# Order of the key projections, attention transposes by channel halves, and one dequantisation on GpSimd, in an adaLN block

## What was changed

Four things are changed. In the loop, TensorE makes the keys of batch b+2 for both channel halves one after the other, and only then turns the dequantised FFN input of batch b-3; ScalarE evacuates in that order. The transposes of the attention output go over all parts of channel half 0 first and then over half 1, each with its own semaphore increment, and ScalarE waits for each half by itself; its wait for the residual x is moved behind the evacuation. The second normalisation of batch 4 on ScalarE comes after the FP8 conversion of batch 3 and the exponentials of batch 6, instead of ahead of them. And batch 3 is dequantised on GpSimd, in step 5 between the sixth and the seventh addition, instead of on VectorE after the loop.

```diff
 GpSimd, loop
                 add(b, 6)
+                if not has(b + 3):
+                    dequantise_early(b - 2)
                 add(b, 7)
                 gate_projection(b)
             modulate(pool, nc.gpsimd, LAST - 3)
 TensorE, attention_transposes
-                for i, n in enumerate(FAR[::-1] + [0]):
-                    if n == 0:
-                        pe.wait_ge(s_add, NADD * (b + 1))
-                    else:
-                        pe.wait_ge(s_pv, NO * b + n + 1)
-                    part = product_tiles(b, n)
-                    for t in range(tiles_of(n), NT):
-                        for c in range(NC):
+                pe.wait_ge(s_pv, NO * (b + 1))
+                for c in range(NC):
+                    for i, n in enumerate(FAR[::-1] + [0]):
+                        if n == 0:
+                            pe.wait_ge(s_add, NADD * (b + 1))
+                        part = product_tiles(b, n)
+                        for t in range(tiles_of(n), NT):
                             mm = nc.tensor.matmul(...)
-                mm.then_inc(s_attp, 1)
+                    mm.then_inc(s_attp, 1)
 TensorE, loop
                 if ahead:
                     k_rows(b + 2, 1)
+                    k_rows(b + 2, 0)
                 if post:
                     xd_transposes(b - 3)
-                if ahead:
-                    k_rows(b + 2, 0)
 ScalarE, evacuate_attention
-                act.wait_ge(s_attp, b + 1)
                 if b > 0:
                     act.wait_ge(s_yp, 2 * b)
-                act.wait_ge(s_xres, 16 * b + 16)
                 for c in range(NC):
+                    act.wait_ge(s_attp, NC * b + c + 1)
                     nc.scalar.activation(attnT[:, c, :], ps67[:, c, :], ...)
                 if b < LAST - 2:
                     evacuate_v(b + 2, 0)
+                act.wait_ge(s_xres, 16 * b + 16)
 ScalarE, loop
                 if ahead:
                     evacuate_k(b + 2, 1)
+                    evacuate_k(b + 2, 0)
                 if has(b - 3):
                     evacuate_xd(b - 3)
-                if ahead:
-                    evacuate_k(b + 2, 0)
...
                 copy_scores(b + 1)
                 if ahead:
                     seed_q(b + 2)
-                if not norm1:
-                    norm_after(b - 1)
 
             quantised(LAST - 4)
             exps(LAST - 1)
+            norm_after(LAST - 3)
             evacuate_v(LAST, 1)
             evacuate_xd(LAST - 4)
 VectorE, after the loop
             b = LAST - 1
             softmax_max(b)
-            scale_to_psum()
-            dequantise(LAST - 4)
             softmax_weights(b)
             pv_product(b, 0)
             pv_product(b, 1)
             qk(b, 0)
             block_maxima(LAST - 3)
             quantise(LAST - 3)
```

More of the change, by code:

```diff
@@ L265, in adaln_block @@
         s_z = sem("zq_ready")
-        s_scale = sem("block_factor_beside_scores")
         s_q8 = sem("q8_ready")
@@ L921, in summed_attention @@
                                                   is_transpose=True, skip_group_check=True)
-                mm.then_inc(s_attp, 1)
+                mm.then_inc(s_attp, NC)
             def last_product(n):
@@ L1357, in evacuate_summed @@
                 act.wait_ge(s_vm, means_of(b) + 1)
-                act.wait_ge(s_attp, b + 1)
+                act.wait_ge(s_attp, NC * (b + 1))
                 act.wait_ge(s_yp, 2 * b)
@@ L1515, in _ @@
                     evacuate_k(b + 2, 1)
+                    evacuate_k(b + 2, 0)
                 if has(b - 3):
                     evacuate_xd(b - 3)
-                if ahead:
-                    evacuate_k(b + 2, 0)
-                if has(b - 3):
                     seed_ffn(b - 3)
@@ L1747, in block_maxima @@
                 dve.wait_ge(s_post, NPOST * n - 2)
-                if 0 < b < TAIL - 1:
+                if 0 < b < TAIL - 1 or b == TAIL:
                     dve.wait_ge(s_xd, b)
@@ L1771, in invert_scales @@
                 nc.vector.reciprocal(beside_scores, kept_scale[:, :]).then_inc(s_post, 1)
-            def scale_to_psum():
-                nc.vector.tensor_copy(beside_scores, mx_scale[:, :]).then_inc(s_scale, 1)
-                dve.wait_ge(s_scale, 1)
             def shift_sixth():
@@ L1789, in dequantise @@
                 src, dst = (q8, xd) if b < LAST else (q8_last, zq_last)
-                scale = beside_scores if b == TAIL - 1 else block_scales(b)[1]
+                scale = block_scales(b)[1]
                 nc.vector.tensor_tensor(dst[:, t, :].rearrange("p t (g k) -> p (t g) k", k=BLOCK),
@@ L1848, in pv_product @@
                     if 1 < b < LAST:
-                        dve.wait_ge(s_attp, b - 1)
+                        dve.wait_ge(s_attp, NC * (b - 1))
                     dst = pv_buf[:, b % 2] if b < LAST else last_out(0)
@@ L1854, in pv_product @@
                     if b > 0:
-                        dve.wait_ge(s_attp, b)
+                        dve.wait_ge(s_attp, NC * b)
                     dst = far_buf[FAR.index(n)]
```

## The program it belongs to

```python
# x: (8, 512, 256) f32, 16 heads of 16; mask: key i - 2**k and i itself
mod = (silu(c) @ wmod).reshape(8, 6, 1, -1)
sa, ca, ga, sb, cb, gb = ...           # gates ga, gb kept at |.| >= 0.25
h = layernorm(x) * (1 + ca) + sa
q, k, v = h @ Wq.T + bq, h @ Wk.T + bk, h @ Wv.T + bv      # by heads
scores = where(mask, q k^T, 0) / sqrt(16)
x = x + ga * ((softmax(scores) @ v) @ Wo.T + bo)
h = layernorm(x) * (1 + cb) + sb
# FFN: rows of h and of the weight in blocks of 32, each divided by
# max|block| / 7.5, rounded to the FP6 E2M3 grid, multiplied back
x = x + gb * (mx6(h) @ mx6(weight).T + bias)
```

## Baseline

| | us |
|---|---|
| median of 3 runs | 281.88 |
| the profiled execution, its own time | 282.66 |
| its span in the profile | 280.8 |
| busy, VectorE | 254.6 (91%) |
| busy, TensorE matmul | 255.1 (91%) |
| busy, ScalarE | 209.8 (75%) |
| busy, GpSimd | 200.2 (71%) |

### Profiler output for the unedited kernel

One profiled execution on the slowest core, in us unless ns is written; L12 is line 12 of the kernel. 1 busy time (PEld: TensorE's weight loads), 2 busy tenths in 40 slices (PEclk: granted clock), 3 DMA queues, 4 the chain that ended last, 5 costly groups with the idle time before them and its releaser, 6 DMA issues.

```text
span 280.8 us, 4383 instructions
## 1 busy us (share of the span) xinstructions
PE 255.1 (91%) x1356; PEld 161.7 (58%) x1356; DVE 254.6 (91%) x323; ACT 209.8 (75%) x564; POOL 200.2 (71%) x152
## 2 busy tenths in 40 slices
PE   6999996899999998988999899989998988997885
PEld 1754553258636742664558554774557755895664
DVE  3699799999999999999979996999979999999980
ACT  2377887876787995698969987998776676676753
POOL 6201439794976599989997899889999899935100
PEclk9999999999999999999999999999999899999999
DMA  7752986695784599247943597039822875640006
GB/s 222 189 197 76 321 282 198 215 348 187 217 289 150 164 281 295 74 162 244 341 144 96 195 362 247 16 90 368 261 94 84 265 222 178 218 145 14 0 3 224
DMA packets 54387, 53.90 MB, mean 192 GB/s; under 512 B 4095, under 2 KB 52813, under 8 KB 54365
## 3 DMA queue, kind: packets, MB, share of 16 engines
q1 hardware_dynamic: 54364, 53.63, 59.8%
HBM read 44.89 MB, written 8.72 MB: 191 GB/s over the span
## 4 chain that ended last, share of the span: by engine, by line
DVE 33%; PE 27%; ACT 16%; POOL 12%; issue 8%; DMA 2%; SPq 0%; DVEq 0%; POOLq 0%; ACTq 0%
POOL pv_buf L677 8%; DVE prod L1736 8%; DVE pv_buf L1869 6%; PE ps L1089 6%; PE ps L958 5%; ACT x_norm L1196 4%; DVE prod L1869 4%; DVE prod L1725 3%; PE ps L838 3%; PE ps L901 3%; PE ps L856 2%; DMA pv_buf<-in_L_wmod 2%; POOL x_norm L385 2%; ACT x L1239 2%; ACT ps L1342 1%
## 5 line engine op out<-in xcount | busy, mean ns | idle before, releaser
L677 POOL TENSOR_TENSOR pv_buf<-pv_buf 128x1024 f32<-128x1024 f32 x48 | 113.7, 2369 | 10.4 <-DVE pv_buf L1869 6.4
L1736 DVE TENSOR_TENSOR prod<-ps,kT 128x1024 f32<-128x1024 f32 (+4 forms) x70 | 75.0, 1106 | 0.0
L1869 DVE TENSOR_TENSOR pv_buf<-v_shift,ps 128x1024 f32<-128x1024 f32 x49 | 59.0, 1209 | 0.0
L856 PE MATMUL ps<-wT,h_cen 128*128 128x256 f32 x128 | 29.9, 379 | 0.0
L827 PE MATMUL ps<-hT,wT 128*128 128x512 f32 x64 | 29.6, 595 | 0.3 <-ACT hT L1285 0.2
L838 PE MATMUL ps<-hT,wT 128*128 128x512 f32 x64 | 29.4, 599 | 0.0
L1010 PE MATMUL ps<-wo_g,w_raw 128*128 128x256 f32 x112 | 28.1, 397 | 0.0
L856 PEld LDWEIGHTS ps<-wT,h_cen 128*128 128x128 f32 x128 | 23.9, 190 | 6.4 <-issue 3.8
L958 PE MATMUL ps<-prod,sel_sum 128*32 128x512 f32 x208 | 25.0, 598 | 0.6 <-DVE prod L1725 0.3
L1010 PEld LDWEIGHTS ps<-wo_g,w_raw 128*128 128x128 f32 x112 | 22.3, 199 | 4.0 <-issue 0.3
L658 POOL TENSOR_TENSOR rstd<-var,minus_half 128x4 f32<-128x4 f32 x8 | 8.1, 1015 | 22.2 <-ACT var L1223 21.0
(11 more groups left out here) (218 smaller groups left out, 570.1 us busy)
## 6 DMA issues: line engine op xcount, KB each, us to landing
v_shift<-v_rows SPq DMA_DIRECT2D x56, 512.0 KB, 5.6
x_in<-in_L_attn_x SPq DMA_DIRECT2D x8, 512.0 KB, 3.8
v_rows<-v_base SPq DMA_DIRECT2D x8, 512.0 KB, 2.9
x_res<-in_L_attn_x SPq DMA_DIRECT2D x8, 512.0 KB, 6.1
out_x<-outb SPq DMA_DIRECT2D x5, 512.0 KB, 3.8
rows_mod<-mod_rows SPq DMA_DIRECT2D x7, 256.0 KB, 5.3
x<-in_L_wmod SPq DMA_DIRECT2D x1, 1024.0 KB, 8.3
row_ga<-mod_rows SPq DMA_DIRECT2D x8, 128.0 KB, 3.5
```

What stands on the lines that cost most here:

```text
L677: nc.gpsimd.tensor_tensor(dst, dst, ring(b, n)[:, t:NT, :], ALU.add).then_inc(s_add, 1)
L856: mm = nc.tensor.matmul(ps23[:, k2, col:col + D], h_cen[:, k, P * t:P * t + P], wT[:, 2, k, :], start=(t % 2 == 0 and k == 0), stop=(t % 2 ...
L1736: nc.vector.tensor_tensor(prod[:, n, :, o:L], ps01[:, :, o:L], kT[:, b % 2, :, 0:L - o], ALU.mult).then_inc(s_prod, 1)
L1869: nc.vector.tensor_tensor(dst[:, at, :].rearrange("p t (h e) -> p t h e", e=DH), v_n.rearrange("p t (h e) -> p t h e", e=DH), weights, ALU ...
```

## On the chip

New time over old: 0.9967, so close to no change.

| | before | after |
|---|---|---|
| median of 20 runs each, us | 282.13 (281.5 to 283.81) | 281.57 (280.42 to 282.28) |
| ratio after / before | | 0.9967, 95% interval 0.9954 to 0.998 |
| the profiled execution, its own time, us | 282.66 | 282.01 |
| its span, us | 280.8 | 280.3 |

A forecast was written before the change was run, and what follows sets the result against it. Four engines were taken to bind in turn in steps 3 to 5 and just behind them. The sum was 281.88 - 2.2 + 1.9 - 0.6 = 281.0 us, with a range of 279.3 to 282.9 us.

The forecast's parts named there:

- The keys fill an idle time on the chain: Steps 3 and 4: second key projection runs in TensorE's idle time; VectorE gains 2.2 us, GpSimd nearly as much.
- The dequantisation holds up batch 4's modulation: Step 5, GpSimd: batch 3's dequantisation adds 1.91 us ahead of batch 4's modulation, which ends at about 215.5 us.
- VectorE's freed time is lost in a new wait: Batch 4's block maxima: VectorE waits for GpSimd, losing nearly all it won; only 0.3 us is left.
- The halves, and shorter waits near the end: Attention by halves lets ScalarE start a little sooner; with shorter waits near the end, 0.6 us gained.
- TensorE no longer close to binding behind the loop: Behind the loop: TensorE, released early for batch 3's FFN, is ahead and not close to binding; no size given.

## Review

### Why the prediction came out as it did

The forecast was 0.9 us faster than 281.88 us, and 0.9 us were measured by the ratio (0.6 by the medians). The main cause of the result is a gain of about 2.7 us, most of which was given back in a new wait of VectorE for GpSimd. With only the keys of both channel halves put ahead of the FFN input's transposes, the kernel took 0.9903 of the time before (279.88 us). With only batch 3's codes made sooner and its dequantisation moved to GpSimd, it took 1.0064 of it (284.36 us). The product of the two is 0.9966, and the ratio of the whole change 0.9967. The price of the move is GpSimd's time: with batch 3 dequantised on VectorE again and all else as changed, the kernel took 0.99 of the time before (279.72 us).

- **The keys fill an idle time on the chain.** Forecast: 1.1 us in each of steps 3 and 4, so 2.2 in all for VectorE, and nearly as much for GpSimd. The mechanism is right, the size was low. TensorE's whole 1.30 us before the FFN input's transposes went, and VectorE's waits for the scores fell from 1.88 to 0.56 us and from 2.21 to 0.87. Counted from the start of batch 0's softmax, which comes at a different time in each trace, VectorE was 2.66 us ahead at the softmax of batch 6. GpSimd followed in full: with only the keys put first, its modulation of batch 4 ended 2.60 us sooner. The idle time in TensorE's row, 1.30 us a step, was a better estimate than 1.1.
- **The dequantisation holds up batch 4's modulation.** Forecast: 1.9 us on GpSimd ahead of it, its end at 215.5 us. It ended at 215.76 us, in a trace that ran 0.85 us late from the setup on, so at 214.9 us on the clock of the trace before. The dequantisation took 1.91 us, as batch 4's had. It moved the modulation's end by 1.71 us when it was moved alone, and cost 1.63 us beside the other changes; where the other 0.2 to 0.3 us went is open. There was a little slack as well: before, VectorE took the maxima 0.25 us after GpSimd was done, which the forecast called no slack, so with the move alone VectorE's maxima came 1.50 us later and not 1.9.
- **VectorE's freed time is lost in a new wait.** Forecast so, and found: in the changed kernel VectorE waits 3.47 us for GpSimd. The forecast freed VectorE of 1.6 us of waiting and of the multiplication (1.2 us), but left out that the weights of batch 6 then wait 0.87 us for ScalarE's exponentials: with the move alone VectorE came to the modulation 1.85 us sooner. As GpSimd set the pace there, this cost nothing. Between 204 and 216 us GpSimd is busy for 11.92 of 12 us, VectorE for 7.52.
- **The halves, and shorter waits near the end: 0.6 us.** This is the term that was wrong. With both channel halves of the attention transposed together again the kernel took 0.996 of the time before, no more than with them apart: the halves shorten a wait of TensorE from 1.23 to 0.57 us, and TensorE has slack there. For the waits near the end the traces show 0.25 us at most: the changed kernel is 1.08 us ahead at batch 4's maxima and 1.33 us at its last result. All four partial kernels show the same 0.21 to 0.25 us, whatever they change, so even these are not shown to come from the change.
- **TensorE no longer close to binding behind the loop.** Forecast as an effect of batch 3's early release. In the changed kernel the wait of 0.18 us for the scores of batch 7 is gone, and TensorE itself waits there for VectorE's products (0.58 and 0.68 us). That the early release did this is not shown: in the trace of the kernel before TensorE's clock had fallen just ahead of this stretch (0.72 from 214 to 220 us), and the wait of 0.18 us is also gone with only the keys put first.

The sum by the traces is 2.66 - 1.58 = 1.08 us at batch 4's maxima, where 1.58 is what is lost since the softmax of batch 6, and 1.33 us at the last result. The forecast's was 2.2 - 1.9 + 0.6 = 0.9. The keys' term was 0.46 us too low, the move's took off 0.32 us too much, and the last term was at least 0.35 us too high. These errors cancel in part, so the closeness of the total is partly luck. The timed runs allow a gain of 0.6 to 1.3 us (the interval of the ratio).

The Trainium skill, "Perfetto Trace Analysis", section Optimizing Scalar/DVE Operations, says that with a saturated VectorE it may make sense to move work to ScalarE or even to GpSimd, and warns that it might not help because GpSimd and VectorE share a read port. It did not help in this case. What the runs show as the loss is that GpSimd had no free time ahead of batch 4's modulation (11.70 of 12 us busy before, 11.92 after); nothing here shows the port as its cause.

The Trainium skill, "GPSIMD Engine Reference", section Engine selection, puts GpSimd at about half of VectorE's speed for operations of two inputs. Batch 3's dequantisation took 1.22 us on VectorE before and 1.91 us on GpSimd after, a factor of 1.57, so GpSimd lost less here. The two are not quite the same work: VectorE read the scales from PSUM, GpSimd from SBUF.

### What to carry to other kernels

An engine with 71% of busy time over the span, as GpSimd here, can be the one that binds in a stretch: look at its timeline between its last wait and the result that others wait for. Here no idle time lay in it: of the 1.91 us put there 1.71 came out at its end, and what was taken off VectorE turned into a wait. Where an in-order engine idles before an instruction while a later one has its inputs, try to swap them: the idle time (1.30 us a step here) was a good estimate of the gain, as the chain ran on from there. And measure the parts of a change one by one even if the whole is faster: here one part alone gives 2.7 us and another costs 1.8, so the kernel with only the keys put first is the better one. Whether GpSimd could dequantise batch 3 behind the modulation was not tried.

### What the runs showed of the hardware that was not expected

The softmax of batch 0 starts between 31.11 and 32.87 us in the six profiled executions, on unchanged code. Between the kernel before and the kernel after, the difference arises in VectorE's setup waits for TensorE. These 1.8 us are twice the effect that was measured, so these single traces are compared from a common event on.

TensorE's granted clock fell in some executions and not in others. The first place is around the projection of batch 5. The engines' busy time and the clock from 214 to 220 us, with only the keys put first and in the kernel after:

```profile
core 0: us, PE busy (x) PEld busy (x) DVE busy (x) ACT busy (x) POOL busy (x), PEclk, DMA share, GB/s
...
214.00:220.00 6.00, 6.00 (x21) 4.69 (x21) 5.90 (x8) 3.39 (x11) 5.00 (x3) 0.72 0.68 182
```

```profile
214.00:220.00 6.00, 5.63 (x27) 4.42 (x25) 4.10 (x6) 2.53 (x9) 5.29 (x3) 1.00 0.44 86
```

The granted clock is 0.72 there with only the keys put first (a mean of 1.2 GHz and 2.4 GHz), and 1.00 in the kernel after. By the timelines, not shown here, the eight matmuls of one half of that projection took 1.89 us at full clock, 2.75 us with only the keys put first and 3.57 us in the kernel before, where the clock was 0.72 as well. In both TensorE had just idled for 1.20 us. But with batch 3's move alone it had idled for 1.20 us too, and the clock stayed at 1.00, so the idle time by itself does not explain the fall. This fall cost little: with only the keys put first VectorE's last result stands at 237.28 us after batch 0's softmax, and at 237.15 in the changed kernel with batch 3 dequantised on VectorE, whose clock stayed at 1.00 there.

The second place is near the end, and there the fall did cost time. With only the keys put first, the clock from 260 to 262 us and the sixteen matmuls of the FFN that begin there, and then the same matmuls in the kernel before:

```profile
core 0: us, PE busy (x) PEld busy (x) DVE busy (x) ACT busy (x) POOL busy (x), PEclk, DMA share, GB/s
...
260.00:262.00 2.00, 2.00 (x6) 1.55 (x6) 1.93 (x4) 1.72 (x5) 1.15 (x1) 0.50 0.00 0
```

```profile
260.22 4.86 PE L1089 MATMUL ps<-wf_g,w_raw 128*128 128x256 f32 x16
```

```profile
262.48 3.62 PE L1089 MATMUL ps<-wf_g,w_raw 128*128 128x256 f32 x16
```

They took 4.86 us against 3.62 (clock 1.00). With batch 3's move alone they took 5.16 us, and the clock was 0.50 from 264 to 266 us. In these two traces 9.6 and 9.7 us pass from VectorE's last result to the end of the span, in the other four 8.6 to 8.7. So a fall this late cost 1.0 us. What set it off is open: TensorE had idled 0.98 and 0.97 us shortly before, and 1.02 us in the kernel before, where the clock stayed at 1.00. How many of the unprofiled runs it touched cannot be told.
